# A mixture-of-experts block on one core: a token's two gates travel with its row instead of being gathered apart

## The chip, the core and the metric

The kernel runs on one core of a Trainium2 chip, in one launch. The metric is the device time in microseconds. A core has TensorE (PE; its weight loads are listed as PEld), VectorE (DVE), ScalarE (ACT), GpSimd (POOL) and SyncE (SP), which each take their instructions in program order and wait for each other by semaphores, and 16 DMA engines.

## The reference, cut to what matters

Eight batches of 512 tokens with 256 features pass an attention block and then a block of eight experts. Of each token the two experts with the largest softmax weight count, and their weights, divided by their sum, are the token's two gates:

```python
weights = softmax(x @ gate_w.T + expert_bias)
top_w, top_i = top_k(weights, 2)
top_w = top_w / (top_w.sum(-1, keepdims=True) + 1e-6)
out = zeros_like(x)
for e in range(8):
    h = gelu(x @ w_up[e].T)
    y = h @ w_down[e].T
    out = out + sparse_w[..., e:e + 1] * y      # top_w at top_i, else 0
out = layernorm(out) + x                        # then scaled by gb and added to the residual
```

Here x is the normed, modulated output of the attention block; the kernel calls its rows h2.

## The kernel before

Four stages run one after another, each ended by a barrier of all engines: `prepare`, `attention`, `route` and `experts`. Attention goes batch by batch. Near the end of a batch SyncE stores its 512 normed rows to `h2_rows` in DRAM (`store_h2`, L622, 4,096 rows of 256 floats in the end) and the residual to `rest_rows`.

`route` works out which token goes where. Of each expert the tokens are cut into tiles of 256 (`ROWS`), two halves (`TT`) of 128 each; with 4,096 tokens twice there can be at most 39 tiles, and 39 are run (`RUN_TILES`, numbered 0 to 38). With the data of this run 37 of them hold tokens, and the last two are empty. VectorE computes softmax, the two largest weights and `kept.gates` (L1498), ranks the tokens by expert, and with a product on PE (L1595) finds for each place in a tile which (choice, token) pair fills it, `found`. From that come `kept.tokens` (the row to gather, L1556), `kept.places` [.., 0, ..] (the row of `sums` to add the result to, or a spare row, L1580) and `kept.places` [.., 1, ..] (the row of the gate, L1583). SyncE's queue in this stage takes the weights of two experts (L1326), then the store of all gates to `gate_rows` (L1427), the residual `kept.rest` (L1428) and the scale `kept.gb` (L1429), and SyncE waits for all of it before the stage ends (L1430, L1431). POOL gathers the rows of the first two tiles as soon as `kept.tokens` is there (L1457).

In `experts` each engine walks the 39 tiles (`by_tiles`: steps 0 and 1 apart, a loop over pairs, step 38 apart; u is the tile's parity and picks one of two buffers). In step t:

- PE turns the rows of tile t + 1 (`turn`, L1858), then does the two products of tile t, up (L1871) and down (L1886), 48 matmuls each; for an empty tile it only raises the semaphores (L1905 to L1907).
- VectorE splits the turned rows of tile t + 1 in two bf16 parts (`split_x`, L1796, L1798), then four times a block of gelu's result (L1808, L1810).
- ScalarE does two of four gelus of tile t (L1758), then `result` of tile t - 1 (L1767), which multiplies each row of the down product by its gate into `yo`, then the other two gelus. `result` waits for the gates' gather (`gates_in`).
- POOL, in this order: `load(t + 2)` copies two columns of `kept.tokens` (L1686) and issues the two gathers of 128 rows each (L1690); `load_gates(t)` waits until all scatters up to tile t - 2 have landed (`y_out`), copies the places (L1698) and issues the two gathers of gates, 128 floats each (L1702); `scatter(t - 1)` waits for all earlier scatters and for `result` and adds the rows of `yo` to `sums` with two indirect DMAs (L1713). After step 38 follows `scatter(38)`.

SyncE loads the weights of the later experts and then waits until the scatters of all tiles with tokens have landed (L1669), and loads `sums` batch by batch (L1671). VectorE takes statistics (L1819, L1822), centres (L1828) and, when POOL has raised the variances to the power -0.5 (`deviations`, L1735, L1737, behind POOL's last scatter), finishes half of each batch (L1836); ScalarE and POOL do the other half (L1785, L1743), and SyncE stores the output (L1676).

Of the kernel before, what the change touches and what calls it, by code (L numbers as in the profile page):

```python
# [15 lines left out]
P = 128  # L16
# [484 lines left out]
def attention(nc, ahead, logits, x, h1t, mod_rows, ext_rows, splits, w_up_t, w_down_t, w_parts, rest_rows, h2_rows, sums):  # L501
# [11 lines left out]
    with ExitStack() as ctx:  # L513
# [92 lines left out]
        def _(sp):  # L606
# [12 lines left out]
            def store_h2(b):  # L619
                sp.wait_ge(h2_done, (b + 1) * TB)  # L620
                apart(sp, sp_passed)
                sp.dma_start(h2_rows[bass.ds(b * S, S), :].rearrange("(t p) d -> p t d", p=P), xb[:, :, :]).then_inc(h2_out, 16)  # L622

# [686 lines left out]

TT = 2
ROWS = TT * P
MAX_TILES = 2 * B * S // ROWS + NE - 1
# [16 lines left out]
class Kept:  # L1330


    def __init__(self, nc, ctx):
        def sb(name, shape, dt=F32):
            return ctx.enter_context(nc.sbuf_tensor("k_" + name, shape, dt))

        self.rest = sb("rest", [P, NT, D])
        self.gb = sb("gb", [P, B, D])
        self.w_ready = [ctx.enter_context(nc.semaphore(f"k_w_ready{slot}")) for slot in range(2)]
        self.gates = sb("gates", [P, 2, NT])  # L1340
        self.rows = sb("rows", [P, 2, NT], U32)
        self.tokens = sb("tokens", [P, TABLE * TT], U32)
        self.places = sb("places", [P, TABLE, 2, TT], U32)
        self.scattered = sb("scattered", [P, 1], I32)
        self.tiles = sb("tiles", [P, 2, TABLE], I32)
        self.filled = sb("filled", [P, NE], I32)
        self.xg = sb("xg", [P, 2, TT, D])
        self.x_in = [ctx.enter_context(nc.semaphore(f"k_x_in{slot}")) for slot in range(2)]
        self.wu = sb("wu", [P, 2, PIECES, DC, NI], BF16)
        self.wd = sb("wd", [P, 2, PIECES, NIC, D], BF16)  # L1350


def route(nc, kept, logits, rest_rows, mod_rows, e_bias, w_parts, gate_rows, h2_rows):

# [5 lines left out]
    with ExitStack() as ctx:  # L1360
# [60 lines left out]
        @block.sync  # L1421
        def _(sp):
            for e in range(2):
                load_weights(sp, kept, w_parts, e)

            sp.wait_ge(gates_set, 2)
            sp.dma_start(gate_rows.rearrange("(p i) a -> p (i a)", p=P), kept.gates[:, :, :].rearrange("p k t -> p (k t)")).then_inc(gates_out, 16)  # L1427
            sp.dma_start(kept.rest[:, :, :], rest_rows.rearrange("b (t p) d -> p (b t) d", p=P)).then_inc(kept_in, 16)  # L1428
            sp.dma_start(kept.gb[:, :, :], mod_rows[:, 5 * D:6 * D].unsqueeze(0).to_broadcast([P, B, D])).then_inc(kept_in, 16)  # L1429
            sp.wait_ge(gates_out, 16)  # L1430
            sp.wait_ge(kept_in, 32)  # L1431

        @block.gpsimd
        def _(pool):
# [18 lines left out]

            pool.wait_ge(tokens_set, 1)
            for u in range(2):
                for i in range(TT):
# [10 lines left out]
        def _(dve):  # L1467
# [29 lines left out]
            for k in range(2):  # L1497
                dve.tensor_tensor(kept.gates[:, k, :], top[:, :, k], per_tok[:, 3, :], ALU.mult).then_inc(gates_set, 1)  # L1498
            link(dve.tensor_copy(top_f[:, :, :], top_i[:, :, 0:2]))
# [79 lines left out]
            link(ins)  # L1579
            dve.tensor_scalar(kept.places[:, :, 0, :], by_tile[:, 2, :, :], -1.0, None, ALU.add)  # L1580
            link(dve.tensor_scalar(source[:, 3, :], found[:, 1, :], -1.0, float(2 * NT), ALU.add, ALU.mult))
            link(dve.tensor_tensor(source[:, 3, :], source[:, 3, :], found[:, 0, :], ALU.add))
            dve.tensor_scalar(kept.places[:, :, 1, :], by_tile[:, 3, :, :], 0.0, None, ALU.max)  # L1583

# [14 lines left out]

def experts(nc, kept, ident, w_parts, h2_rows, gate_rows, sums, out):  # L1600

# [4 lines left out]
    with ExitStack() as ctx:  # L1606
# [6 lines left out]
        tokens = sb("tokens", [P, 2, TT], U32)  # L1613
        places = sb("places", [P, 2, 2, TT], U32)
        gates = sb("gates", [P, 2, TT])
# [13 lines left out]

        gates_in = [sem("gates_in0"), sem("gates_in1")]  # L1630
        turned, x_split, upped, gelued, g_split, downed, y_ready = (
# [48 lines left out]
        def _(pool):  # L1680
            def load(t, u):

                at_least(pool, turned, t - 1)
                apart(pool, pool_passed)

                pool.tensor_copy(tokens[:, u, :], kept.tokens[:, bass.ds(t * TT, TT)]).then_inc(tokens_set, 1)  # L1686
# [5 lines left out]

            def load_gates(t, u):


                at_least(pool, y_out, (t - 1) * 16 * TT)
                apart(pool, pool_passed)
                pool.tensor_copy(places[:, u, :, :], kept.places[:, bass.ds(t, 1), :, :].rearrange("p a k i -> p (a k) i")).then_inc(places_set, 1)  # L1698
                pool.wait_ge(places_set, t + 1)
                apart(pool, pool_passed)  # L1700
                for i in range(TT):
                    pool.indirect_dma_start(gates[:, u, i:i + 1], None, gate_rows,  # L1702
                                            bass.IndirectOffsetOnAxis(ap=places[:, u, 1, i:i + 1], axis=0)).then_inc(gates_in[u], 16)

            def scatter(t, u):


                at_least(pool, y_out, t * 16 * TT)
                apart(pool, pool_passed)
                pool.wait_ge(y_ready, (t + 1) * TT)  # L1710
                apart(pool, pool_passed)
                for i in range(TT):
                    pool.indirect_dma_start(sums, bass.IndirectOffsetOnAxis(ap=places[:, u, 0, i:i + 1], axis=0),  # L1713
                                            yo[:, u, i, :], None, compute_op=ALU.add).then_inc(y_out, 16)

            def step(t, u):
                if not is_last(t):
                    load(t + 2, u)
                load_gates(t, u)
                if not isinstance(t, int) or t > 0:  # L1720
                    scatter(t - 1, 1 - u)
# [30 lines left out]
        def _(act):  # L1752
# [7 lines left out]
            def result(t, u):  # L1760

                act.wait_ge(downed, t + 2)
                act.wait_ge(gates_in[u], (t - u) * 16 + 32)

# [26 lines left out]
        def _(dve):  # L1791
            def split_x(t, u):
# [5 lines left out]
                dve.tensor_tensor(xp[:, u, 1, :], ps_x[:, u, :], xp[:, u, 0, :], ALU.subtract).then_inc(x_split, 1)  # L1798

            def step(t, u):  # L1800
                if not is_last(t):
# [3 lines left out]
                for j in range(BANKS):  # L1805
# [3 lines left out]
                    dve.wait_ge(g_high, t * BANKS + j + 1)  # L1809
                    dve.tensor_tensor(gp[:, u, 1, at], g[:, j, :], gp[:, u, 0, at], ALU.subtract).then_inc(g_split, 1)  # L1810

            split_x(0, 0)
            by_tiles(dve, step)

# [99 lines left out]
def adaln_block(nc, x, w_qkv, b_qkv, w_out, b_out, rel_rev, gate_t, expert_bias, w_up_t, w_down_t, c_t, wmod, out):  # L1914
# [8 lines left out]
    w_parts = scratch("w_parts", (NE, 2, PIECES, P, WN), BF16)  # L1923
    h2_rows = scratch("h2_rows", (B * S, D))
    gate_rows = scratch("gate_rows", (2 * B * S, 1))
    sums = scratch("sums", (B * S + ROWS, D))
    with ExitStack() as ctx:
# [9 lines left out]
        kept = Kept(nc, ctx)  # L1937
        route(nc, kept, logits, rest_rows, mod_rows, e_bias, w_parts, gate_rows, h2_rows)
        experts(nc, kept, ident, w_parts, h2_rows, gate_rows, sums, out)

# [32 lines left out]
```

## Time and profile before

| | |
|---|---|
| median of 3 runs | 1275.29 us (1274.6 to 1277.65) |
| the profiled execution | 1278.43 us |
| its span, first to last instruction | 1276.7 us |
| attention ends, routing begins | 742 us into the span |
| first row of a tile turned in the experts stage | 793.8 us |
| last full tile's matmuls end | 1213 us |
| busy: PE, DVE, ACT, POOL | 1105.3, 783.3, 633.4, 832.1 us |

Times in rows are microseconds from the start of the span. A row of the timeline has the start, the duration, the engine, the line, the operation with its output and inputs, and in brackets how long the engine stood idle before it and who released it. `SPq` is SyncE issuing DMAs, whose transfers last beyond that row; `DMA_INDIRECT` on POOL is likewise the issue of a gather or scatter. In the chain of waits a DMA row reaches from the issue to the landing that released the next piece.

### The profile page before, as it was taken

What the parts mean: (1) busy time and instruction counts of PE and PEld (TensorE: products, weight loads), DVE (VectorE), ACT (ScalarE), POOL (GpSimd) and SP (SyncE); (2) the same over time, 40 slices, a digit from 0 to 9 for tenths busy, and PEclk for the clock granted to TensorE, in tenths of its full rate; (3) what the DMA queues carried; (4) which work ended last, traced back from release to release, by engine and by line L of the source; (5) the groups of instructions that cost most, each with busy time, mean ns of one, the idle gap of its engine ahead of it and who ended that gap; (6) DMA issues with size and microseconds to landing.
All of it is one profiled execution on the core that took longest, in us unless ns stands there. A gap on an engine that the chain in (4) does not pass through costs nothing. (4 is left out here: it accounts for less than half of the span.)

```text
span 1276.7 us, 30578 instructions
## 1 busy us (share of the span) xinstructions
PE 1105.3 (87%) x11290; PEld 882.5 (69%) x11291; DVE 783.3 (61%) x2073; ACT 633.4 (50%) x904; POOL 832.1 (65%) x925
## 2 busy tenths in 40 slices
PE   5559999999999999999999717999999999999900
PEld 3237777777777777777777613888888888888800
DVE  4626668567576675766868566555555555555567
ACT  3438786776767777777777400222222222222222
POOL 2337587687776887768857521566766666666656
PEclk9769999999999999999999955999999999999955
DMA  8985854863558537565273182242434344432364
GB/s 281 289 213 130 245 146 115 202 142 99 139 141 190 140 100 161 141 139 170 61 180 101 69 281 66 39 113 48 115 49 108 47 111 112 90 74 45 45 163 135
DMA packets 122892, 167.14 MB, mean 131 GB/s; under 512 B 13048, under 2 KB 99320, under 8 KB 122784
## 3 DMA queue, kind: packets, MB, share of 16 engines
q1 hardware_dynamic: 103200, 137.59, 39.7%
q0 software_dynamic: 19584, 28.11, 11.9%
q8 instruction: 68, 1.11, 0.4%
q14 instruction: 40, 0.33, 0.1%
HBM read 105.22 MB, written 60.44 MB: 130 GB/s over the span
## 5 line engine op out<-in xcount | busy, mean ns | idle before, releaser
L983 DVE CUSTOM_DVE_ANT_0 b_sn<-b_ps_s,s_tile 128x512 f32<-128x512 f32 x512 | 341.5, 689 | 194.6 <-PE b_ps_s L1136 191.5
L920 ACT ACTIVATE b_pt<-b_ps_t 128x1024 f32<-128x1024 f32 x256 | 259.2, 1016 | 74.2 <-PE b_ps_t L1150 74.2
L1150 PE MATMUL b_ps_t<-ident,b_sn 128*128 128x128 f32 x2048 | 268.6, 274 | 3.1 <-POOL b_sn L820 2.0
L1150 PEld LDWEIGHTS b_ps_t<-ident,b_sn 128*128 128x128 f32 x2048 | 237.4, 141 | 41.0 <-issue 10.7
L1758 ACT ACTIVATE d_g<-d_ps_u 128x512 f32<-128x512 f32 x156 | 92.8, 598 | 305.8 <-PE d_ps_u L1871 216.5
L820 POOL TENSOR_SCALAR b_sn<-b_sn,b_mn 128x512 f32<-128x512 f32 x256 | 175.9, 698 | 97.8 <-DVE b_mn L983 97.4
L912 ACT ACTIVATE b_sn<-b_sn,b_mn 128x512 f32<-128x512 f32 x256 | 182.2, 723 | 94.6 <-DVE b_mn L983 87.5
L1136 PE MATMUL b_ps_s<-s_ks,s_qs 96*128 96x512 bf16 x512 | 179.2, 386 | 30.0 <-PEq L145 19.7
L1871 PE MATMUL d_ps_u<-d_xp,k_wu 128*128 128x256 bf16 x1776 | 201.5, 274 | 0.1
L1886 PE MATMUL d_ps_y<-k_wd,d_gp 128*128 128x256 bf16 x1776 | 199.9, 273 | 0.0
L1871 PEld LDWEIGHTS d_ps_u<-d_xp,k_wu 128*128 128x128 bf16 x1776 | 173.4, 98 | 21.9 <-issue 0.9
L1886 PEld LDWEIGHTS d_ps_y<-k_wd,d_gp 128*128 128x128 bf16 x1776 | 173.8, 98 | 20.1
L1713 POOL DMA_INDIRECT sums<-d_yo,d_places x78 | 131.4, 1684 | 59.1 <-issue 27.0
L1164 PE MATMUL b_ps_o<-b_pt,s_v 128*32 128x128 f32 x4096 | 138.4, 276 | 0.1
L1164 PEld LDWEIGHTS b_ps_o<-b_pt,s_v 128*32 128x32 f32 x4096 | 104.0, 109 | 40.8 <-ACT b_pt L920 36.5
L1796 DVE CAST d_xp<-d_ps_x 128x512 bf16<-128x512 f32 x39 | 27.0, 692 | 141.6 <-PE d_ps_x L1858 137.7
L1810 DVE TENSOR_TENSOR d_gp<-d_g,d_gp 128x512 bf16<-128x512 f32 x156 | 108.8, 697 | 5.4
L1690 POOL DMA_INDIRECT k_xg<-h_rows,d_tokens x76 | 76.3, 1004 | 44.6 <-POOL d_tokens L1686 30.8
L1702 POOL DMA_INDIRECT d_gates<-gate_rows,d_places x78 | 76.0, 974 | 43.1 <-issue 21.5
L1808 DVE CAST d_gp<-d_g 128x512 bf16<-128x512 f32 x156 | 68.6, 440 | 54.6 <-ACT d_g L1758 38.7
L1136 PEld LDWEIGHTS b_ps_s<-s_ks,s_qs 96*128 96x128 bf16 x512 | 43.8, 98 | 62.8 <-DVE b_mn L983 37.2
L757 POOL TENSOR_TENSOR b_w_split<-b_w_raw,b_w_split 128x1024 bf16<-128x1024 f32 x32 | 68.8, 2150 | 0.0
(237 smaller groups left out, 1171.4 us busy)
## 6 DMA issues: line engine op xcount, KB each, us to landing
w_parts<-b_w_split SPq DMA_DIRECT2D x32, 512.0 KB, 3.6
splits<-s_parts SPq DMA_DIRECT2D x32, 384.0 KB, 3.2
s_qs<-splits SPq DMA_DIRECT2D x96, 128.0 KB, 5.9
s_ks<-splits SPq DMA_DIRECT2D x96, 128.0 KB, 7.5
b_w_raw<-in_w_up_t SPq DMA_DIRECT2D x16, 512.0 KB, 11.1
b_w_raw<-in_w_down_t SPq DMA_DIRECT2D x16, 512.0 KB, 7.4
k_wu<-w_parts SPq DMA_DIRECT2D x8, 1024.0 KB
k_wd<-w_parts SPq DMA_DIRECT2D x8, 1024.0 KB
```

What stands on the lines that cost most here:

```text
L820: pool.tensor_scalar(sn[:, n % 2, t, :], sn[:, n % 2, t, :], -1.0, mn[:, n % 2, t:t + 1], ALU.mult, ALU.add).then_inc(lower_pool, 1)
L912: act.activation(sn[:, n % 2, t, :], sn[:, n % 2, t, :], ACT.Identity, bias=mn[:, n % 2, t:t + 1], scale=-1.0).then_inc(lower_act, 1)
L920: act.activation(pt[:, m, 2 * pair:2 * pair + 2, :], ps_t[:, 2 * pair:2 * pair + 2, :], ACT.Exp).then_inc(exped, 1)
L983: dve.tensor_tensor_reduce(sn[:, n % 2, t, :], ps_s[:, t % 2, :], ahead.tile[:, n, at:at + S], -1.0, BIG, ALU.add, ALU.min, mn[:, n % 2, t ...
L1136: pe.matmul(ps_s[:, t % 2, :], qs[:, half, m, t * P:(t + 1) * P], ks[:, half, m, :], start=True, stop=True).then_inc(scored, 1)
L1150: mm = pe.transpose(ps_t[:, j, t * P:(t + 1) * P], sn[:, m, t, j * P:(j + 1) * P], ident[:, :])
L1164: mm = pe.matmul(ps_o[2 * DK * t:2 * DK * (t + 1), n % TB * P:(n % TB + 1) * P], v[:, j, n, :], pt[:, n % 2, j, t * P:(t + 1) * P], start= ...
L1713: pool.indirect_dma_start(sums, bass.IndirectOffsetOnAxis(ap=places[:, u, 0, i:i + 1], axis=0), yo[:, u, i, :], None, compute_op=ALU.add). ...
L1758: act.activation(g[:, j, :], ps_u[:, j, :], ACT.Gelu).then_inc(gelued, 1)
L1810: dve.tensor_tensor(gp[:, u, 1, at], g[:, j, :], gp[:, u, 0, at], ALU.subtract).then_inc(g_split, 1)
L1871: mm = pe.matmul(ps_u[:, j // 2, j % 2 * ROWS:(j % 2 + 1) * ROWS], kept.wu[:, slot, w, c, j * P:(j + 1) * P], xp[:, u, x, c * ROWS:(c + 1) ...
L1886: mm = pe.matmul(ps_y[:, i, 0:D], gp[:, u, x, j * ROWS + i * P:j * ROWS + (i + 1) * P], kept.wd[:, slot, w, j, :], start=(j == 0 and n == ...
```

## The change

`h2_rows` gets two more columns, `GW` = 258, in which the token's two gates stand behind its normed row. The batches' stores write the first 256 columns; in `route` the store of gates now writes those two columns of all 4,096 rows, from `kept.gates`, which is laid out with the pair innermost. POOL waits for that store ahead of its first gathers. The gathers of rows take 258 columns, into `xg` of that width, and the gathers of gates and `gate_rows` are gone. Instead `route` computes `kept.choice`, for each place in a tile the pair (1, 0), (0, 1) or, where the place is empty, (0, 0); VectorE multiplies the gathered pair by it and adds the two products (`choose_gates`), after the last split of its step, for the next tile. ScalarE's `result` waits for that. Since the gathered pair must be read before its buffer is filled again, POOL's `load` waits for `gates_chosen` too.

```diff
-                sp.dma_start(h2_rows[bass.ds(b * S, S), :].rearrange("(t p) d -> p t d", p=P), xb[:, :, :]).then_inc(h2_out, 16)
+                sp.dma_start(h2_rows[bass.ds(b * S, S), 0:D].rearrange("(t p) d -> p t d", p=P), xb[:, :, :]).then_inc(h2_out, 16)
...
+GW = D + 2
...
-        self.gates = sb("gates", [P, 2, NT])
+        self.gates = sb("gates", [P, NT, 2])
...
-        self.places = sb("places", [P, TABLE, 2, TT], U32)
+        self.places = sb("places", [P, TABLE, TT], U32)
+        self.choice = sb("choice", [P, TABLE, TT, 2])
...
-        self.xg = sb("xg", [P, 2, TT, D])
+        self.xg = sb("xg", [P, 2, TT, GW])
...
-            sp.dma_start(gate_rows.rearrange("(p i) a -> p (i a)", p=P), kept.gates[:, :, :].rearrange("p k t -> p (k t)")).then_inc(gates_out, 16)
+            sp.dma_start(h2_rows.rearrange("(t p) d -> p t d", p=P)[:, :, D:GW], kept.gates[:, :, :],
+                         allow_slow_non_contiguous=True).then_inc(gates_out, 16)
...
             pool.wait_ge(tokens_set, 1)
+            pool.wait_ge(gates_out, 16)
...
-                dve.tensor_tensor(kept.gates[:, k, :], top[:, :, k], per_tok[:, 3, :], ALU.mult).then_inc(gates_set, 1)
+                dve.tensor_tensor(kept.gates[:, :, k], top[:, :, k], per_tok[:, 3, :], ALU.mult).then_inc(gates_set, 1)
...
-            dve.tensor_scalar(kept.places[:, :, 0, :], by_tile[:, 2, :, :], -1.0, None, ALU.add)
-            link(dve.tensor_scalar(source[:, 3, :], found[:, 1, :], -1.0, float(2 * NT), ALU.add, ALU.mult))
-            link(dve.tensor_tensor(source[:, 3, :], source[:, 3, :], found[:, 0, :], ALU.add))
-            dve.tensor_scalar(kept.places[:, :, 1, :], by_tile[:, 3, :, :], 0.0, None, ALU.max)
+            dve.tensor_scalar(kept.places[:, :, :], by_tile[:, 2, :, :], -1.0, None, ALU.add)
+            dve.tensor_scalar(kept.choice[:, :, :, 1], by_tile[:, 0, :, :], float(B * S), None, ALU.is_gt)
+            link(dve.tensor_scalar(source[:, 3, :], source[:, 0, :], 0.0, None, ALU.is_gt))
+            dve.tensor_tensor(kept.choice[:, :, :, 0], by_tile[:, 3, :, :], kept.choice[:, :, :, 1], ALU.subtract)
...
-        gates_in = [sem("gates_in0"), sem("gates_in1")]
+        gates_chosen, gates_ready = sem("gates_chosen"), sem("gates_ready")
...
+                at_least(pool, gates_chosen, t - 1)
+                apart(pool, pool_passed)
...
-            def load_gates(t, u):
+            def take_places(t, u):
                 at_least(pool, y_out, (t - 1) * 16 * TT)
                 apart(pool, pool_passed)
-                pool.tensor_copy(places[:, u, :, :], kept.places[:, bass.ds(t, 1), :, :].rearrange("p a k i -> p (a k) i")).then_inc(places_set, 1)
+                pool.tensor_copy(places[:, u, :], kept.places[:, bass.ds(t, 1), :].rearrange("p a i -> p (a i)")).then_inc(places_set, 1)
+            def scatter(t, u):
+                at_least(pool, y_out, t * 16 * TT)
+                apart(pool, pool_passed)
                 pool.wait_ge(places_set, t + 1)
-                apart(pool, pool_passed)
-                for i in range(TT):
-                    pool.indirect_dma_start(gates[:, u, i:i + 1], None, gate_rows,
-                                            bass.IndirectOffsetOnAxis(ap=places[:, u, 1, i:i + 1], axis=0)).then_inc(gates_in[u], 16)
-            def scatter(t, u):
-                at_least(pool, y_out, t * 16 * TT)
                 apart(pool, pool_passed)
                 pool.wait_ge(y_ready, (t + 1) * TT)
                 apart(pool, pool_passed)
                 for i in range(TT):
-                    pool.indirect_dma_start(sums, bass.IndirectOffsetOnAxis(ap=places[:, u, 0, i:i + 1], axis=0),
+                    pool.indirect_dma_start(sums, bass.IndirectOffsetOnAxis(ap=places[:, u, i:i + 1], axis=0),
                                             yo[:, u, i, :], None, compute_op=ALU.add).then_inc(y_out, 16)
...
-                load_gates(t, u)
+                take_places(t, u)
...
-                act.wait_ge(gates_in[u], (t - u) * 16 + 32)
+                act.wait_ge(gates_ready, t + 1)
...
+            def choose_gates(t, u):
+                dve.wait_ge(x_in[u], (t - u) * 16 + 32)
+                at_least(dve, y_ready, (t - 1) * TT)
+                dve.tensor_tensor(both_gates[:, u, :, :], xg[:, u, :, D:GW],
+                                  kept.choice[:, bass.ds(t, 1), :, :].rearrange("p a i k -> p (a i) k"), ALU.mult).then_inc(gates_chosen, 1)
+                dve.wait_ge(gates_chosen, t + 1)
+                dve.tensor_tensor(gates[:, u, :], both_gates[:, u, :, 0], both_gates[:, u, :, 1], ALU.add).then_inc(gates_ready, 1)
...
+                if not is_last(t):
+                    choose_gates(t + 1, 1 - u)
...
+            choose_gates(0, 0)
...
-    h2_rows = scratch("h2_rows", (B * S, D))
-    gate_rows = scratch("gate_rows", (2 * B * S, 1))
+    h2_rows = scratch("h2_rows", (B * S, GW))
```

POOL at the end of the experts stage, from step 37 (the second half of the loop's last turn) to the scatter of step 38. Before:

```order
L1698 COPY d_places<-k_places 128x4
L1702 DMA d_gates<-gate_rows,d_places 128x1 [waits d_places_set]
L1702 DMA d_gates<-gate_rows,d_places 128x1
L1710 REGISTER_ALU [waits d_y_out]
L1713 DMA sums<-d_yo,d_places 4352x256 [waits d_y_ready]
L1713 DMA sums<-d_yo,d_places 4352x256
L1647 REGISTER_ALU
L1647 COMPARE_AND_BRANCH
L1698 COPY d_places<-k_places 128x4 [waits d_y_out]
L1702 DMA d_gates<-gate_rows,d_places 128x1 [waits d_places_set]
L1702 DMA d_gates<-gate_rows,d_places 128x1
L1713 DMA sums<-d_yo,d_places 4352x256 [waits d_y_out,d_y_ready]
```

With the change:

```order
L1706 COPY d_places<-k_places 128x2
L1718 DMA sums<-d_yo,d_places 4352x256 [waits d_y_out,d_places_set,d_y_ready]
L1718 DMA sums<-d_yo,d_places 4352x256
L1653 REGISTER_ALU
L1653 COMPARE_AND_BRANCH
L1706 COPY d_places<-k_places 128x2 [waits d_y_out]
L1718 DMA sums<-d_yo,d_places 4352x256 [waits d_y_out,d_places_set,d_y_ready]
L1718 DMA sums<-d_yo,d_places 4352x256
L1718 DMA sums<-d_yo,d_places 4352x256 [waits d_y_out,d_places_set,d_y_ready]
```

The gathers of gates between the copy of places and the scatter are gone, in both steps.

VectorE in the loop, from the last split of one step (`d_gp`) to the split of the next tile's turned rows (`d_xp`). Before:

```order
L1807 REGISTER_ALU
L1808 CAST d_gp<-d_g 128x512 [waits d_gelued]
L1810 TENSOR_TENSOR d_gp<-d_g,d_gp 128x512 [waits d_g_high]
L1793 REGISTER_ALU
L43 ISA [waits d_turned]
L1796 CAST d_xp<-d_ps_x 128x512 [waits d_upped]
L1798 TENSOR_TENSOR d_xp<-d_ps_x,d_xp 128x512 [waits d_x_high]
```

With the change:

```order
L1822 REGISTER_ALU
L1823 CAST d_gp<-d_g 128x512 [waits d_gelued]
L1825 TENSOR_TENSOR d_gp<-d_g,d_gp 128x512 [waits d_g_high]
L1807 ISA
L43 REGISTER_ALU [waits k_x_in1]
L1810 ISA [waits d_y_ready]
L1810 TENSOR_TENSOR d_both_gates<-k_xg,k_choice 128x4
L1813 TENSOR_TENSOR d_gates<-d_both_gates 128x2 [waits d_gates_chosen]
L1798 REGISTER_ALU
L1801 CAST d_xp<-d_ps_x 128x512 [waits d_upped,d_turned]
L1803 TENSOR_TENSOR d_xp<-d_ps_x,d_xp 128x512 [waits d_x_high]
```

The two operations of `choose_gates` and their waits stand between the last split of a step and the first of the next.

## Rows read from the trace of the kernel before

**Rows 1.** Windows view, two experts tiles: stretch, us, busy time (instructions), clock, DMA, GB/s

```profile
1000.00:1022.50 22.50, 22.11 (x201) 19.41 (x200) 11.88 (x20) 6.22 (x12) 15.49 (x17) 1.00 0.29 47
```

**Rows 2.** Page, costliest groups: busy us, mean ns | idle before, releasers

```profile
L1702 POOL DMA_INDIRECT d_gates<-gate_rows,d_places x78 | 76.0, 974 | 43.1 <-issue 21.5
```

**Rows 3.** Timeline, two experts steps: start us, duration, engine, line, operation [idle <- releaser]

```profile
1003.64 0.83 ACT L1767 ACTIVATE d_yo<-d_ps_y,d_gates 128x256 f32<-128x256 f32 x2
...
1005.29 1.67 POOL L1713 DMA_INDIRECT sums<-d_yo,d_places  x1 [1.23 <-issue]
...
1006.90 0.69 DVE L1810 TENSOR_TENSOR d_gp<-d_g,d_gp 128x512 bf16<-128x512 f32 x1
...
1008.49 0.76 POOL L1686 COPY d_tokens<-k_tokens 128x2 uint32 x1
...
1011.54 0.69 DVE L1796 CAST d_xp<-d_ps_x 128x512 bf16<-128x512 f32 x1 [3.94 <-PE d_ps_x L1858]
1011.83 0.96 POOL L1690 DMA_INDIRECT k_xg<-h_rows,d_tokens  x1 [0.72 <-issue]
...
1022.28 0.63 PE L1858 MATMUL d_ps_x<-ident,k_xg 128*128 128x128 f32 x4 [0.39 <-issue]
```

**Rows 4.** Timeline of POOL alone, end of the experts stage

```profile
1214.72 0.20 POOL L1698 COPY d_places<-k_places 128x4 uint32 x1
...
1217.49 1.07 POOL L1702 DMA_INDIRECT d_gates<-gate_rows,d_places  x1 [0.31 <-issue]
1218.87 1.63 POOL L1713 DMA_INDIRECT sums<-d_yo,d_places  x1 [0.30 <-issue]
...
1224.50 0.39 POOL L1698 COPY d_places<-k_places 128x4 uint32<-128x4 uint32 x1 [2.11 <-DMA sums<-d_yo,d_places]
...
1228.34 1.61 POOL L1713 DMA_INDIRECT sums<-d_yo,d_places  x1 [0.30 <-issue]
1230.26 1.57 POOL L1713 DMA_INDIRECT sums<-d_yo,d_places  x1 [0.30 <-issue]
1240.30 1.55 POOL L1713 DMA_INDIRECT sums<-d_yo,d_places  x1 [8.46 <-DMA sums<-d_yo,d_places]
```

**Rows 5.** Timeline of all engines, same stretch

```profile
1214.71 0.84 ACT L1767 ACTIVATE d_yo<-d_ps_y,d_gates 128x256 f32<-128x256 f32 x2
...
1221.27 0.84 ACT L1767 ACTIVATE d_yo<-d_ps_y,d_gates 128x256 f32<-128x256 f32 x2 [2.15 <-issue]
...
1224.35 7.93 SPq L1671 DMA_DIRECT2D d_y<-sums  x8
...
1228.29 1.41 DVE L1819 BATCH_NORM_STATS2 d_stats<-d_y 128x6 f32<-128x256 f32 x4 [3.44 <-DMA d_y<-sums]
...
1245.82 2.68 DVE L1836 SCALAR_TENSOR_TENSOR d_y<-d_y,d_rstd,k_rest 128x256 f32<-128x256 f32 x4 [7.98 <-POOL d_rstd L1737]
```

**Rows 6.** Chain of waits, same stretch: start us, us, what

```profile
1220.80 3.54 DMA sums<-d_yo,d_places
...
1230.26 9.17 DMA sums<-d_yo,d_places
```

**Rows 7.** Timeline, routing stage

```profile
753.50 0.33 SPq L1427 DMA_DIRECT2D gate_rows<-k_gates  x1
...
754.36 7.80 SPq L1429 DMA_DIRECT2D k_gb<-mod_rows  x1
...
791.42 0.24 DVE L1583 TENSOR_SCALAR k_places<-c_source 128x82 uint32<-128x82 f32 x1
```

**Rows 8.** SyncE queue's waits, whole run: us in total, times, longest

```profile
SPq L1431 <- DMA k_gb<-mod_rows: 9.0, 1, 9.0
```

**Rows 9.** DMA view, windows 10.6:10.8, 754:755, 1242:1243: packets, MB, engine share

```profile
q1 hardware_dynamic: 264, 0.02, 104.8%
...
q1 hardware_dynamic: 159, 0.04, 20.3%
...
q0 software_dynamic: 68, 0.07, 65.8%
```

More of the change, by code:

```diff
@@ L1350, in __init__, with route @@
         self.wd = sb("wd", [P, 2, PIECES, NIC, D], BF16)
-def route(nc, kept, logits, rest_rows, mod_rows, e_bias, w_parts, gate_rows, h2_rows):
+def route(nc, kept, logits, rest_rows, mod_rows, e_bias, w_parts, h2_rows):
     FILLS = TABLE * TT
@@ L1597, in _, with experts @@
             mm.then_inc(tokens_found, 1)
-def experts(nc, kept, ident, w_parts, h2_rows, gate_rows, sums, out):
+def experts(nc, kept, ident, w_parts, h2_rows, sums, out):
     BANKS = 4
@@ L1613, in experts @@
         tokens = sb("tokens", [P, 2, TT], U32)
-        places = sb("places", [P, 2, 2, TT], U32)
+        places = sb("places", [P, 2, TT], U32)
+        both_gates = sb("both_gates", [P, 2, TT, 2])
         gates = sb("gates", [P, 2, TT])
@@ L1691, in load @@
                                             bass.IndirectOffsetOnAxis(ap=tokens[:, u, i:i + 1], axis=0)).then_inc(x_in[u], 16)
-            def load_gates(t, u):
+            def take_places(t, u):
                 at_least(pool, y_out, (t - 1) * 16 * TT)
                 apart(pool, pool_passed)
-                pool.tensor_copy(places[:, u, :, :], kept.places[:, bass.ds(t, 1), :, :].rearrange("p a k i -> p (a k) i")).then_inc(places_set, 1)
-                pool.wait_ge(places_set, t + 1)
-                apart(pool, pool_passed)
-                for i in range(TT):
-                    pool.indirect_dma_start(gates[:, u, i:i + 1], None, gate_rows,
-                                            bass.IndirectOffsetOnAxis(ap=places[:, u, 1, i:i + 1], axis=0)).then_inc(gates_in[u], 16)
+                pool.tensor_copy(places[:, u, :], kept.places[:, bass.ds(t, 1), :].rearrange("p a i -> p (a i)")).then_inc(places_set, 1)
             def scatter(t, u):
                 at_least(pool, y_out, t * 16 * TT)
+                apart(pool, pool_passed)
+                pool.wait_ge(places_set, t + 1)
                 apart(pool, pool_passed)
@@ L1937, in adaln_block @@
         kept = Kept(nc, ctx)
-        route(nc, kept, logits, rest_rows, mod_rows, e_bias, w_parts, gate_rows, h2_rows)
-        experts(nc, kept, ident, w_parts, h2_rows, gate_rows, sums, out)
+        route(nc, kept, logits, rest_rows, mod_rows, e_bias, w_parts, h2_rows)
+        experts(nc, kept, ident, w_parts, h2_rows, sums, out)
 def kernel(**inputs):
```

## The prediction

> **What bounds the kernel now.** I read the windows view of the experts stage first, then the timeline of two of its steps, then the end of that stage on POOL and beside it, and last the routing stage.
>
> Over two full tiles, 22.5 us, PE is busy 22.11 us, VectorE 11.88 and POOL 15.49 [rows 1]. PE sets the pace, so the gathers of gates, 78 on POOL at 974 ns, 76.0 us in all [rows 2], are not a loss of 76 us: in a full step they lie beside matmuls. The steps show the slack. ScalarE's scaled result ends at 1003.64 + 0.83 = 1004.47 and POOL's scatter starts 0.82 later, at 1005.29: it follows the result, not the gathers [rows 3]. The gather of token rows ends its issue at 1011.83 + 0.96 = 1012.79, and PE turns those rows at 1022.28 [rows 3].
>
> At the end of the stage that cover is gone. Tile 36 is the last with tokens; tiles 37 and 38 are empty, but POOL still does their steps. ScalarE's result of tile 36 is ready at 1214.71 + 0.84 = 1215.55 [rows 5], yet POOL first issues the two gate gathers of tile 37 and starts the scatter of tile 36 at 1218.87 [rows 4]. Its landing, at 1220.80 + 3.54 = 1224.34 [rows 6], starts three things: SyncE's loads of the sums at 1224.35 [rows 5], POOL's step 38 at 1224.50, and through that, after two more gate gathers, the scatter of tile 37 at 1228.34 and 1230.26 [rows 4]. That one lands 9.17 us later, at 1239.43 [rows 6], beside the loads; only then come the scatter of tile 38 at 1240.30 [rows 4] and the deviations, for which VectorE waits 7.98 us until 1245.82 [rows 5]. Gate gathers stand twice on the path that sets the end.
>
> **The change, part by part.**
>
> *Gathers removed, step 37.* The scatter of tile 36 now stands right behind the copy of places. That copy ends at 1214.92; the result, at 1215.55, comes last. With the 0.8 us from a result to its scatter [rows 3] it starts at 1216.35 and not at 1218.87: 2.5 us earlier. With its landing, the loads of the sums start at 1221.85 and VectorE's first statistics at 1228.29 - 2.5 = 1225.8 [rows 5].
>
> *Gathers removed, step 38.* The landing comes at 1221.8, the copy of places 0.16 us behind it (as 1224.50 behind 1224.34) takes 0.39, and with some 0.8 us of handing over the scatter of tile 37 starts near 1223.2; its second half, 1.92 us behind as now [rows 4], at 1225.1. That is 5.1 us earlier than 1230.26. ScalarE's result of tile 37, at 1221.27 behind an idle of 2.15 [rows 5], waited for gates too (2.15 us there at most) and is out of the way.
>
> *Its landing is the unknown.* The scatter of tile 36 took 3.54 us without the loads beside it, that of tile 37 took 9.17 us with them [rows 6]. So it lands between 1225.1 + 3.5 = 1228.6 and 1225.1 + 9.2 = 1234.3. From landing to VectorE's restart is 1245.82 - 1239.43 = 6.4 us now, so the deviations are ready between 1235.0 and 1240.7. VectorE itself has from 1228.29 to 1245.82 - 7.98 = 1237.84, so 9.55 us, of other work first and is free at 1225.8 + 9.5 = 1235.3. The restart falls between 1235.3 and 1240.7: 10.5 to 5.1 us earlier. I take a landing of 7.3 us, two thirds of the way to the loaded row, since the loads are still there: 1232.4, restart 1238.8, **7.0 us earlier**. Behind the restart VectorE runs nearly without a pause in before, so the end moves by the same.
>
> *Gates stored as pairs.* One store of 128 runs of 256 bytes becomes one of 4,096 runs of 8 bytes, 256 for each of 16 DMA engines if they share evenly. The trace has no such write. Nearest: reads of which most are 4 bytes, 264 packets in 104.8% of 0.2 us x 16, so 13 ns each; the present store of gates, 159 packets in 20.3% of 16 us, so 20 ns; the scatter-add packets, 68 in 65.8% of 16 us, so 155 ns [rows 9]. The store so takes from 3.3 to 39.7 us, with 20 ns 5.1 us, and I take the row of the same store. What hides it: the loads of kept.rest and kept.gb queue behind it on SyncE's queue (issued up to 754.36 + 7.80 = 762.16 [rows 7], landed 9.0 us on [rows 8], at 771.2), while the stage ends with VectorE at 791.42 + 0.24 = 791.66 [rows 7]. That is 20.5 us of cover. The present store, issued at 753.50 [rows 7], has its packets in the window 754 to 755 [rows 9], so it is out in some 1.5 us; a store of up to 22.0 us, 86 ns a write, costs nothing, and beyond that each us is one of the end's. POOL's new wait for the store, ahead of its first gathers, has more cover still, because kept.gb lands after the store. The last operations of the routing stage on VectorE are four before and four after, of the same size: nothing.
>
> *The choice on VectorE.* Two operations a step, 4 and 2 columns wide; the nearest row is the 82-column one of 0.24 us [rows 7], so up to some 0.5 us, with handing over 1 us at most. They stand behind the last split of a step, which ends at 1006.90 + 0.69 = 1007.59, where VectorE then idles 3.94 us until 1011.54 [rows 3]: free. Without that idle they would cost 39 x 0.5 us.
>
> *POOL's new wait.* The copy of tokens starts at 1008.49 [rows 3], and the choice would end at 1008.1 to 1008.6: a wait of 0 to 0.1 us. Queued behind it on POOL are the two row gathers, the places and the scatter; for the gathers PE waits, with the rows landing at 1012.79 + 3.5 = 1016.3 (the scatter's landing as price) against 1022.28: 6 us of cover. The scatter waits for ScalarE anyway. Cost nothing.
>
> *Rows of 258 columns.* Gathers move 0.8% more, under the same 6 us; stores of the normed rows go to a wider pitch, and SyncE's list of waits has none for them. Nothing, with up to 1 us kept in the range.
>
> The sum: 7.0 us. The profiled execution takes 1278.43 us, 1276.7 of it span, so 1271.4 after. The median of the runs is 3.1 us lower, 1275.29, and so I forecast **1268.3 us** for it.
>
> **The rivals.**
>
> *Fast landing.* The scatter of tile 37 finds its queue empty, where in before gathers of gates stood ahead of it, and lands as unloaded: VectorE becomes the bound and the gain is 10.5 us, 1264.8. Against it: the one loaded row is 9.17 [rows 6]. The Trainium skill, "DMA: Bandwidth & Descriptors", section "Queues, rings and completion order", says that a DMA engine takes turns between its queues, packet by packet; by that rule this rival would hold. The 9.17 us does not bear it out.
>
> *Late landing.* The scatter of tile 37 stays late as long as the loads run. They now start 15.1 us ahead of its landing (1224.35 to 1239.43 [rows 5, 6]); if that distance holds, only the first 2.5 us are left: 1272.8, which can't be told from no change, since within 0.3% (3.8 us) is about what a measurement of this kernel can tell. For it: the landing comes towards the end of the loads. Against: in before the scatter itself was issued only 4.0 us behind the first load, now 1.4.
>
> *Slow store.* The 8-byte writes cost as much as the scatter-add's packets, 155 ns. Then the store takes 39.7 us, kept.gb lands at 771.2 + 38.2 = 809.4 and the routing stage ends 17.7 us later; less 7.0, that is 10.7 us slower, 1286.0. It costs from 86 ns on, eats the whole gain at 113 ns and is slower by 3.8 us at 128 ns. For it: nothing in the trace writes so little per run. Against: the two other small-packet rows are at 13 and 20 ns [rows 9]. The Trainium skill, "DMA: Bandwidth & Descriptors", section "Specifications", says that a transfer below 512 bytes is done as a read, a change and a write. That speaks against this change, and this rival is what it would mean with the row of the scatter-add as its price; the store of 256-byte runs, also below 512, shows 20 ns and not that price.
>
> *The choice is not free.* If its operations and POOL's wait took 0.15 us in each of 37 steps from PE, 5.5 us of the 7.0 would be gone: 1273.8. PE's 22.11 of 22.5 us shows no wait that this could lengthen.
>
> **How the numbers follow.** Forecast as reasoned, 1264.8 to 1270.2 with 1268.3 the likeliest: 0.54. Fast landing: 0.15. Late landing: 0.14. Choice not free: 0.05. Slow store: 0.12, the part of it near 113 ns, about 0.02, ends within 0.3%. So faster 0.69, same 0.21, slower 0.10. The range runs from the fast landing to just above the late one, 1264.0 to 1273.5, and leaves out the slow store and part of the rest, under 0.2.
>
> **What would show it.** Right: no operation between the copy of places and the scatter of tile 36, which starts near 1.6 us after that copy; the first load of the sums 2.5 us earlier against the last matmul; the two halves of the scatter of tile 37 behind it within 3.4 us; VectorE's wait for the deviations down from 7.98 to between 0 and 5.5 us; tile periods in the middle unchanged. Wrong: the store of gates takes over 22 us and SyncE's wait for kept.gb, not VectorE, ends the routing stage; or VectorE's wait is as long as before, and the scatter of tile 37 still lands 15 us behind the first load.

## The result, and the profile after

The change makes the kernel a little faster: 1268.44 us (median of 9 runs, 1264.52 to 1272.56) against 1274.5 us (median of 9, 1271.05 to 1277.65). The ratio is 0.9957, 95% interval 0.9940 to 0.9974, so 3.3 to 7.6 us are gone. The profiled execution takes 1268.14 us, 1266.4 of it span, 10.3 less than the span before. 3.3 us of these are not the change's: in this execution the routing stage began at 738.86 us instead of 742.17, and the experiments below, with either code ahead of it, turn their first row of a tile between 786.5 and 790.4 us (but for store_x6), where the one profile before has 793.8. So I compare against ScalarE's result of tile 36, at 1214.71 before [rows 5] and 1212.51 now: whatever moved by 2.2 us only followed the start.

POOL's timeline at the end of the experts stage, after (columns as in [rows 3]), answers to [rows 4]:

```profile
1212.49 0.19 POOL L1706 COPY d_places<-k_places 128x2 uint32 x1
1214.16 1.67 POOL L1718 DMA_INDIRECT sums<-d_yo,d_places  x1 [1.48 <-ACT d_yo L1772]
...
1219.81 0.48 POOL L1706 COPY d_places<-k_places 128x2 uint32<-128x2 uint32 x1 [2.08 <-DMA sums<-d_yo,d_places]
1220.75 1.67 POOL L1718 DMA_INDIRECT sums<-d_yo,d_places  x1 [0.46 <-ACT d_yo L1772]
1222.72 1.57 POOL L1718 DMA_INDIRECT sums<-d_yo,d_places  x1 [0.30 <-issue]
1230.59 1.56 POOL L1718 DMA_INDIRECT sums<-d_yo,d_places  x1 [6.30 <-DMA sums<-d_yo,d_places]
...
1233.47 0.86 POOL L1740 TENSOR_SCALAR d_rstd<-d_mv 128x8 f32<-128x8 f32 x1
...
1237.11 2.81 POOL L1748 TENSOR_TENSOR d_y<-d_y,k_rest 128x512 f32<-128x512 f32 x2 [1.02 <-ACT d_y L1790]
```

The other engines in the same stretch, answering to [rows 5], and the chain of waits, to [rows 6]:

```profile
1212.51 0.84 ACT L1772 ACTIVATE d_yo<-d_ps_y,d_gates 128x256 f32<-128x256 f32 x2
...
1219.66 7.36 SPq L1677 DMA_DIRECT2D d_y<-sums  x8
...
1223.42 1.41 DVE L1837 BATCH_NORM_STATS2 d_stats<-d_y 128x6 f32<-128x256 f32 x4 [1.38 <-DMA d_y<-sums]
...
1236.12 2.68 DVE L1854 SCALAR_TENSOR_TENSOR d_y<-d_y,d_rstd,k_rest 128x256 f32<-128x256 f32 x4 [3.15 <-POOL d_rstd L1742]
```

```profile
1216.13 3.51 DMA sums<-d_yo,d_places
...
1222.72 6.91 DMA sums<-d_yo,d_places
```

The copy of places and the scatter of tile 36 now stand side by side, and the scatter waits for ScalarE, not behind gathers. Less the 2.2 us, it starts 2.5 us earlier (1218.87 to 1214.16), the loads of the sums 2.5 us, the second half of the scatter of tile 37 5.3 us (1230.26 to 1222.72), VectorE's restart 7.5 us (1245.82 to 1236.12), and the end of the span 8.1 us.

The steady steps (windows view of two tiles, answering to [rows 1], and VectorE's timeline):

```profile
1000.00:1022.50 22.50, 22.02 (x202) 19.50 (x200) 12.15 (x24) 6.20 (x12) 11.60 (x12) 1.00 0.36 75
```

```profile
1003.88 0.69 DVE L1825 TENSOR_TENSOR d_gp<-d_g,d_gp 128x512 bf16<-128x512 f32 x1
1004.49 0.15 DVE L1810 TENSOR_TENSOR d_both_gates<-k_xg,k_choice 128x4 f32<-128x4 f32 x1
1004.68 0.16 DVE L1813 TENSOR_TENSOR d_gates<-d_both_gates 128x2 f32<-128x2 f32 x1
1008.42 0.69 DVE L1801 CAST d_xp<-d_ps_x 128x512 bf16<-128x512 f32 x1 [3.58 <-PE d_ps_x L1876]
```

POOL is relieved by a quarter (15.49 to 11.60 us in the two tiles), the choice lies in VectorE's idle time, and PE gains nothing. It even loses a little. From its turn of tile 2 to its turn of tile 38 it takes 406.0 us, where before it took 404.6. The waits view of PE from 805 to 1205 us shows where, before and then after:

```profile
PE d_ps_x L1858 <- issue: 6.5, 17, 0.5
```

```profile
PE d_ps_x L1876 <- issue: 7.9, 17, 0.6
```

In every second step, the one at which PE's loop begins a new turn, PE stands idle ahead of its turn of rows; these 17 gaps are 1.4 us longer in sum.

In the routing stage the store of pairs takes longer, but under cover. Timeline of SyncE and its waits, after, answering to [rows 7, 8], and the DMA view of the window 753:754:

```profile
750.18 0.36 SPq L1429 DMA_DIRECT2D h_rows<-k_gates  x1
750.59 2.58 SPq L1431 DMA_DIRECT2D k_rest<-rest_rows  x1
753.22 11.71 SPq L1432 DMA_DIRECT2D k_gb<-mod_rows  x1
```

```profile
SPq L1434 <- DMA k_gb<-mod_rows: 8.9, 1, 8.9
```

```profile
DMA packets 943, 0.01 MB, mean 7 GB/s; under 512 B 943, under 2 KB 943, under 8 KB 943
...
q1 hardware_dynamic: 943, 0.01, 65.2%
```

kept.gb lands at 753.22 + 11.71 + 8.9 = 773.8, which is 34.9 us after the stage's first weights load (738.86); before it was 771.2 - 742.17 = 29.0. So the new store delays what is queued behind it by 6 us more than the old one did, and the stage still ends, with PE's first turn, 51.6 (before) and 51.7 us after that first load. The store's own packets are only a part of this: 943 in 65.2% of 16 us are 11 ns each, and 4,090 of the 4,096 lie between 751 and 754. In the DMA view of the window 757:758 the packets of kept.rest behind them take 262 ns each (72 in 118.1% of 16 us), in 760:762 48 ns each (725 in 109.3% of 32 us). Why they start so slowly is not shown.

### The profile page after: what moved, and what is told of

Its sections match the earlier page's. It is cut to its first block and busy times, and to the rows that moved or that the text cites. A ratio compares the mean times of both kernels' runs of the same rounds, so it can differ in the third digit from the quotient of the medians.

```text
span 1266.4 us, 30690 instructions
## 1 busy us (share of the span) xinstructions
PE 1104.2 (87%) x11290; PEld 881.9 (70%) x11291; DVE 789.4 (62%) x2151; ACT 632.2 (50%) x904; POOL 755.4 (60%) x847
## 5 line engine op out<-in xcount | busy, mean ns | idle before, releaser
L1181 PE MATMUL b_ps_m<-s_h,s_wqkv 128*128 128x512 f32 x112 | 54.4, 609 | 0.0
```

## The experiments

All are timed against the kernel before on the same chip.

**Which gathers count.** Three kernels take the gathers of gates out of the kernel before, in part of the steps. ScalarE's wait for a gather goes with it; nothing else of the change is in them.

```diff
-                for i in range(TT):
-                    pool.indirect_dma_start(gates[:, u, i:i + 1], ...
+                if not isinstance(t, int) or t < LAST - 1:      # no37: t != LAST - 1; no0_36: only t >= LAST - 1
+                    for i in range(TT):
+                        pool.indirect_dma_start(gates[:, u, i:i + 1], ...
...
```

no37_38: 

> The kernel before, with the gathers of gates left out in steps 37 and 38 alone (both tiles are empty: what is left out are gates that only scale rows added to the spare rows of the sums). Steps 0 to 36 keep their 74 gathers. POOL's steps 36 to 38 stand outside its loop. Theory (the gain is four gathers that stood on the path behind the last full tile): the whole gain of the change, 5.5 to 6 us below before, near 1268.5 us; scatter of tile 36 about 1.6 us behind the copy of places, VectorE's wait for the deviations down from 7.98 to 2.5 to 4 us. Rival (the gain is 74 gathers less in the full steps, POOL and DMA relieved): at most 1 us below before, near 1274 us.

no37: 

> The kernel before, with the gathers of gates left out in step 37 alone (an empty tile: its gates only scale rows added to the spare rows of the sums). By the prediction's steps: the scatter of tile 36 and with it the loads of the sums 2.5 us earlier; step 38 keeps its two gathers, so the scatter of tile 37 moves by the same 2.5 us, and VectorE restarts 2.5 us earlier if the landing beside the loads keeps its distance from them: near 1272.0 us. Rival (the loads of the sums decide everything, the gathers of step 38 do not count): the whole gain, near 1268.5 us. Rival (only step 38 counts): near 1274.5 us.

no0_36: 

> The kernel before, with the gathers of gates left out in steps 0 to 36 and kept in steps 37 and 38: the part left out is the gates of all full tiles (0.5 stands in their place, so the sums are other numbers). 74 of 78 gathers, 72 of 76 us of POOL, are gone. Theory: within 1 us of before, near 1274.5 us, with VectorE's wait for the deviations at about 8 us as before. Rival (relief in the full steps): the gain of the change, near 1268.5 us.

| kernel | gathers left out | median us | ratio to before, 95% |
|---|---|---|---|
| no37_38 | 4 | 1269.28 | 0.9960 (0.9945 to 0.9974) |
| no37 | 2 | 1272.32 | 0.9982 (0.9970 to 0.9995) |
| no0_36 | 74 | 1274.11 | 0.9997 (0.9987 to 1.0008) |

The medians of before are 1274.27 us beside these. Four gathers of 78, both pairs behind the last full tile, make the change's whole gain; the 74 in full steps make none. The pair of step 37 is worth 2.3 us (1.8 thousandths), as its place on the chain said. The pair of step 38 was not left out alone; the difference of no37 and no37_38 is 3.0 us. In no37, with gathers still in step 38, the landing of tile 37's scatter takes as long as before, 8.98 us against 9.17 [rows 6] (chain of waits of no37):

```profile
1223.38 8.98 DMA sums<-d_yo,d_places
```

no0_36 also tells where the longer gaps at the turn of PE's loop come from: it has neither the choice nor the new wait, and shows them as after does, while no37_38 has 6.5 us as before. Waits view of PE, 805 to 1205 us, of no0_36:

```profile
PE d_ps_x L1869 <- issue: 7.9, 17, 0.6
```

So the loss comes with the absence of gathers from the full steps, not with the choice.

**The order alone.** Gathers kept, but issued behind the scatter:

```diff
-                load_gates(t, u)
                 if not isinstance(t, int) or t > 0:
                     scatter(t - 1, 1 - u)
+                load_gates(t, u)
```

> The kernel before, whole, with one swap: in each step POOL issues the scatter of the tile before and then the copy of places and the two gathers of gates. All 78 gathers stay. Theory (only their place ahead of the scatter counts): the scatter of tile 36 follows ScalarE's result at once, that of tile 37 the landing of tile 36's, so nearly the whole gain of the change, near 1269.5 us (1268 to 1271). Rival (the gathers cost as such, by POOL's time or by DMA): near 1274.5 us.

Measured: 1300.6 us, ratio 1.0189 (1.0161 to 1.0216), 24 us slower. Both theories missed. ScalarE's timeline shows that the landing of the gathers, late now, is waited for, early in the stage and again at its end (of the last row the view names no releaser; that it waits for the gathers of tile 37, issued beside the loads of the sums, is argued):

```profile
857.27 0.84 ACT L1767 ACTIVATE d_yo<-d_ps_y,d_gates 128x256 f32<-128x256 f32 x2 [4.03 <-DMA d_gates<-gate_rows,d_places]
...
1234.80 0.84 ACT L1767 ACTIVATE d_yo<-d_ps_y,d_gates 128x256 f32<-128x256 f32 x2 [2.74 <-DMA d_gates<-gate_rows,d_places]
...
1249.30 0.84 ACT L1767 ACTIVATE d_yo<-d_ps_y,d_gates 128x256 f32<-128x256 f32 x2 [10.06 <-issue]
```

Five steps of PE are 14.5 to 15.2 us long instead of 11.0 to 11.5, one 12.6. These six are the steps in which SyncE issues the next expert's weights (849.54, 908.83, 969.63, 1028.86, 1078.08 and 1124.74 us), just as POOL issues the gathers; in the other full steps ScalarE's result waits for no gather even in this order. So the place ahead of the scatter, which costs time at the end, is what keeps the gathers hidden beside the loads of weights. What gains is to have neither: the gates must be there without a gather of their own.

**What the landing of tile 37's scatter depends on.** The kernel after, with SyncE's loads held until that scatter has landed:

```diff
+            sp.wait_ge(y_out, 16 * TT * (LAST))
             for b in range(B):
                 sp.dma_start(y[:, b * TB:(b + 1) * TB, :], ...
```

> The kernel after, and SyncE holds the loads of the sums until the scatter of the empty tile 37 has landed too. If the loads beside it are what makes its landing 6.9 us and not 3.5, it lands in 3.5 us here; the loads start some 6.6 us later than in after, VectorE has no wait for the deviations and restarts 3 to 4 us later: near 1272 us. If the landing is long by itself, it stays near 6.9 us, the loads start 10 us later, and the end is some 7 us later: near 1275 us.

Measured: 1269.75 us, ratio 0.9964 (0.9954 to 0.9975), only 1.3 us above after, where 1272 was expected. Chain of waits, and timeline of POOL and VectorE, of hold_loads:

```profile
1222.27 3.81 DMA sums<-d_yo,d_places
```

```profile
1236.42 1.40 DVE L1838 BATCH_NORM_STATS2 d_stats<-d_y 128x6 f32<-128x256 f32 x4
...
1236.69 2.49 POOL L1749 TENSOR_TENSOR d_y<-d_y,k_rest 128x512 f32<-128x512 f32 x2 [1.02 <-ACT d_y L1791]
...
1239.58 1.64 DVE L1855 SCALAR_TENSOR_TENSOR d_y<-d_y,d_rstd,k_rest 128x256 f32<-128x256 f32 x4
```

The scatter lands in 3.81 us instead of 6.91: the loads beside it are the rest. VectorE's restart (L1855 here) is 4.3 us later against PE's last turn, but 2.1 us come back behind it: the finish takes 1.64 us here and 2.68 in after (L1854), the centring behind it 3.25 and not 4.25. In after the finish lies beside POOL's sums of y and kept.rest (L1748), here the statistics do.

**Without the empty tiles' scatters.** The kernel after, with a test on POOL:

```diff
+            slots = {t: pool.value_load(kept.tiles[0:1, SLOT, t:t + 1], ...) for t in (LAST - 1, LAST)}
             def scatter(t, u):
+                if isinstance(t, int) and t in slots:
+                    with pool.If(slots[t] == SPARE):
+                        apart(pool, pool_passed)
+                    with pool.Else():
+                        add(t, u)              # the old body, and the wait for its landing
...
-            pool.wait_ge(y_out, 16 * TT * RUN_TILES)
```

The last line is POOL's wait for all scatters at its end, which goes too.

> The kernel after, and POOL tests at tiles 37 and 38 whether the tile is empty, and then leaves out its scatter (rows that would be added to the spare rows of the sums). If what is left of VectorE's wait for the deviations, 3.15 us in the profile after, comes from the landing of the scatter of tile 37, it is gone: about 3.1 us below after, near 1265.3 us, and VectorE runs from the first statistics to the end without a pause over 0.5 us. Rival (POOL's deviations or ScalarE's scaling is next late, or the loads are the bound): 1267 us or above.

Measured: 1264.64 us, ratio 0.9925 (0.9910 to 0.9941), the fastest kernel of this study, 9.6 us under before and 3.8 under after. Timeline of POOL and VectorE, skip_empty:

```profile
1224.06 0.29 POOL L1750 TENSOR_SCALAR d_rstd<-d_mv 128x8 f32<-128x8 f32 x1 [7.05 <-DVE d_mv L1849]
...
1230.07 1.64 DVE L1863 SCALAR_TENSOR_TENSOR d_y<-d_y,d_rstd,k_rest 128x256 f32<-128x256 f32 x4
```

Now POOL waits for VectorE's statistics and VectorE for nobody: the empty tiles' scatters, the landing of tile 37's and the issue of tile 38's behind it, were all that was left of the wait. How the 3.8 us divide between the two was not separated.

**The cover of the store.** The store of pairs issued three and six times (the further ones to rows that nobody reads; all are waited for):

```diff
+            for again in range(2):                               # store_x6: 5
+                sp.dma_start(spare_rows[again, :, :].rearrange("(t p) d -> p t d", p=P)[:, :, D:GW], kept.gates[:, :, :],
+                             allow_slow_non_contiguous=True).then_inc(gates_out, 16)
...
```

> The kernel after, with the store of pairs of gates three times: to its place, and twice to rows of the same pitch that nobody reads; POOL and SyncE wait for all three. In the profile after one such store lands in 7.5 us and moves the landing of kept.gb 6.0 us later, 14 us ahead of the routing stage's end. Theory (a longer store is free as far as that cover reaches): kept.gb 12 us later at most, still 2 us inside, no change from after, near 1268.4 us. Rival (each us of the store is one of the end's): 12 us above after, near 1280 us.

> The kernel after, with the store of pairs of gates six times: to its place, and five times to rows of the same pitch that nobody reads; POOL and SyncE wait for all six. Theory: the five add 30 us to the landing of kept.gb, 14 of them are covered, and the end comes some 16 us later: near 1284 us. If one more store costs only its 11 ns a write (2.8 us of 16 DMA engines), the five add 14 us and it ends within 2 us of after. Rival without a cover: 30 us above after, near 1298 us.

Measured: 1268.04 us, ratio 0.9949 (0.9930 to 0.9968), as after; and 1284.81 us, ratio 1.0080 (1.0056 to 1.0103), 16.4 us above after. In store_x6 (timeline of SyncE, and its waits)

```profile
785.38 11.30 SPq L1435 DMA_DIRECT2D k_gb<-mod_rows  x1
```

```profile
SPq L1437 <- DMA k_gb<-mod_rows: 9.7, 1, 9.7
```

kept.gb lands at 785.38 + 11.30 + 9.7 = 806.4, and PE's first turn follows at 807.04; in store_x3 it lands at 785.4, still ahead of a first turn at 790.01. So the cover is real, two more stores fit under it, and what goes beyond is paid in full. Five stores more moved the landing by 31.5 us against the first weights load: 6.3 us each, or 25 ns a write on each of 16 engines (6.3 us x 16 / 4,096), and not the 11 ns for which a packet of the one store in after shows as busy.

**The gaps at the loop's turn.** Two kernels from the one after: POOL busy where the gathers stood, and six tiles in a turn of the loop.

```diff
+                if not is_last(t):
+                    pool.memset(filler[:, :], 0.0)               # filler
...
-            with engine.Fori(1, RUN_TILES // 2) as i:
-                for u in range(2):
-                    step(i * 2 + u, u)
+            with engine.Fori(0, (LAST - 2) // 6) as i:           # loop6
+                for k in range(6):
+                    step(i * 6 + (2 + k), k % 2)
```

> The kernel after, and POOL writes zeros to a buffer nobody reads (128x2048 bf16, about 2 us) in steps 0 to 37, where the gathers of gates stood. From the first to the last turn of PE but the first step, the profiles with gathers of gates in the full steps take 404.6 to 404.7 us (before, no37, no37_38), those without 405.8 to 406.3 us (after, no0_36, skip_empty, hold_loads, store_x3), all of it in the steps in which PE's loop turns. If POOL's time in the step decides it, 404.7 us here; if the gathers' transfers do, 406 us. The time itself within 2 us of after, near 1268.4 us.

> The kernel after, with six tiles in a turn of every engine's loop in place of two (6 turns for tiles 2 to 37 and not 18). In after a step in which the loop turns takes 11.5 to 11.6 us and the other 11.0 us. If the turn of the loop is the 0.55 us, 12 turns less give 6.6 us: near 1261.8 us. Rival (the two steps differ by their buffers and not by the loop, or longer code costs as much again): near 1268.4 us.

filler: one run of 1268.9 us, the memset takes 1.81 us a step, and PE still needs 406.2 us from tile 2 to tile 38: POOL's time is not it. loop6: 1316.84 us, ratio 1.0330 (1.0304 to 1.0355), 48 us above after, which neither the theory (6.6 less) nor the rival (no change) had. Its DMA view, 805 to 1205 us:

```profile
q8 instruction: 63, 1.03, 1.1%
```

After has there

```profile
q8 instruction: 5, 0.08, 0.1%
```

The kernel with the longer loop keeps fetching instructions, 1 MB in 400 us. The five steps at which its PE loop begins a new turn grow to 16.3 to 17.0 us and the ones behind them to 12.9 to 14.4, which is most of the 48 us. That PE waits there for its instructions is the reading that fits; the waits view names no releaser. So fewer, longer turns are dearer here, not cheaper; why the short loop's turn takes 0.08 us more without the gathers (1.4 us / 17) stays open.

## Why the prediction was right, and where not

Forecast: 1268.3 us, 7.0 less than before. Measured: 1268.44 us, 5.5 less by the ratio (3.3 to 7.6). That the two times agree to 0.1 us is luck: the forecast set out from 1275.29 us, the median of before is 1274.5 over all runs. By its steps:

- *PE sets the pace, the full steps' gathers are hidden.* Shown by no0_36: 74 gathers out, ratio 0.9997. But "tile periods in the middle unchanged" missed: from tile 2 to tile 38 they are 1.4 us longer in sum, 1.2 in no0_36. The term that was taken as nothing is the removal of the hidden gathers; why it costs that is open. "It follows the result, not the gathers" holds for one of the two steps read; in the other the scatter starts at 1016.30, 0.30 behind a gather of gates, and no0_36 shows that this costs nothing there.
- *Step 37, 2.5 us.* 2.5 in the trace, and 2.3 us by no37 alone.
- *Step 38.* The scatter's halves came 1.1 and 3.1 us behind the first load, forecast 1.35 and 3.25.
- *Landing, 7.3 us between 3.5 and 9.2.* 6.91, and 3.81 without loads. Two thirds of the way was a choice that no row gave, so its closeness is in part luck; that the loads make the difference is shown. VectorE's wait fell from 7.98 to 3.15 us, the restart by 7.5 instead of 7.0.
- *Behind the restart the end moves by the same.* 8.1 for 7.5 here, but the assumption is weaker than I took it: hold_loads restarted 4.3 us later and ended 2.2 later.
- *Store, 5.1 us under 20.5 us of cover.* 6.3 us by store_x6, 25 ns a write and not the scatter-add's 155, and free; some 14 us of cover were left over. kept.gb moved by 6 us, where 5.1 less the old store's 1.5 would have been 3.6.
- *Choice and POOL's wait, free.* 0.15 and 0.16 us in VectorE's idle time. The wait of "0 to 0.1 us" was wrong for the first two steps, where POOL stood 2.87 and 4.86 us (1.34 and nothing in before); PE was not late for it.

The sum in the two profiled executions: 8.1 us at the end of the stage, less 1.1 between the stage's start and ScalarE's result of tile 36, so 7.0. That it is the forecast's figure is luck, two misses of a microsecond that cancel: the tail was undersized, the full steps' loss left out.

The rivals: *fast landing* fell, with 6.91 us. The Trainium skill, "DMA: Bandwidth & Descriptors", section "Queues, rings and completion order", has a DMA engine take turns between its queues packet by packet; with 6.91 us beside the loads and 3.81 without, a queue of its own did not make the scatter free of them. *Late landing* fell too: the landing did not keep its 15.1 us from the first load, it came after 10.0. In no37, which keeps the gathers of step 38, it does keep 15.05 us. *Slow store* fell: by store_x6 an 8-byte write takes 25 ns of an engine, near the 20 ns of the 256-byte runs in [rows 9]. The Trainium skill, "DMA: Bandwidth & Descriptors", section "Specifications", has transfers below 512 bytes done as a read, a change and a write; whether these writes were done so no run here shows, and at 25 ns their price is far from the scatter-add's 155. *The choice is not free* fell as a mechanism, though a loss in the full steps of a quarter of its size exists for another reason.

## What to carry to other kernels

Look for an operation's price at the place where its cover ends, here two steps behind the last full tile: 4 of 78 gathers were the whole gain. An operation that stands early in a queue may stand there so that its result lands in time, as the gathers do beside the loads of weights; moving it back without another source for the result costs more than its place did. When the wait left over hangs on work whose result nobody uses, leave out that work: the empty tiles' scatters were worth another 3.8 us here.

## What the hardware showed that I had not expected

- With six tiles in a turn of the loop the engines' code is fetched again and again: 1.03 MB of instructions instead of 0.08 in 400 us, in a kernel 48 us slower.
- Beside a stream of loads a late issue is paid more than once: in no37 the scatter of tile 37 is issued 3.0 us later against the first load than in after, behind two gathers, and lands 5.1 us later. The lateness and the gathers ahead of it were not separated.
- VectorE's finish took 1.0 us more where it lay beside POOL's sums (2.68 against 1.64 us), its statistics there took no more (1.40 against 1.41). The Trainium skill, "SBUF — State Buffer", section "SBUF: two separate sides", says that VectorE and GpSimd share a pair of ports, which one of them locks for a whole instruction, and that a VectorE operation with two inputs in SBUF takes part in this against a GpSimd operation that reads SBUF. These rows agree (the finish has two, the statistics one), though no run here set out to separate it.
- Fewer transfers in a stage can make it longer: without 74 hidden gathers PE's gaps at its loop's turn grew from 6.5 to 7.9 us.
